# First layer: the stack transposes of the next unit behind both halves of the scores

## The chip, the core and the metric

The kernel runs on one core of one Trainium2 chip. The metric is the device time of one execution in microseconds, as the median of several runs; lower is better.

## The reference

A small network on x of 16 images, 16x16 positions, 96 channels, in three blocks, each added to its input. The first block, which the change touches, is an attention over shifted windows of 8x8 positions, 12 heads of 8 channels:

```python
xw = windows(roll(groupnorm(x), -4))               # 64 windows of 64 tokens
q, k, v = split(xw @ qkv_w.T + qb)                 # 12 heads each
qn, kn = q / max(norm(q), 1e-12), k / max(norm(k), 1e-12)
attn = softmax(qn @ kn.T * scale + bias + mask)    # 64 x 64 per head and window
x = x + unroll((attn @ v) @ proj_w.T + proj_b)
```

The second block is a banded causal attention (6 heads, 16 positions back), the third a mixture of 4 experts, of which the best 2 are used. The kernel must return all of it in float32.

## The kernel before, in words

The tokens are cut into 32 units of 128, two units (k = 0 and k = 1) to an image b; unit n is 2b + k. Each engine runs its own program in program order, and semaphores join them. The first layer is a software pipeline: in step n each engine does its part for several units at once. The functions are named by engine: `pe_step` for TensorE, `act_step` for ScalarE, `dve_step` for VectorE, `pool_step` for GpSimd. The middle steps run in a loop of fixed bodies, the first and last steps are written out, with the group norm and the expert weights' preparation between them. No planner orders the work: what stands in a step's function is the order on the engine.

A step of TensorE, in `pe_step`, has these parts:

- A, `pe_first_row_groups` (12 matmuls, L684): for half of the heads, the products of queries and keys of unit n, from `qkT`, into `score_banks[k]`. It waits for `qkT_ready`. Its last matmul raises `row_group_done`.
- T, `pe_stacks` (6 transposes, L664): the stacked queries and keys of unit n + 1 are turned into the bank `stackT_ps`. It waits for `stack_ready` and raises `stackT_ready`.
- B, `pe_second_row_groups` (12 matmuls, L684): the other heads of unit n. It waits for `row_group_done` and raises `scores_ready`. A and B have one line in the profile; they are told apart by their order.
- P, `pe_probs_transpose` (6 transposes, L717): the probabilities of unit n - 1.
- with k = 0 the projection to q, k and v of image b + 2 (L655), with k = 1 the transposes of an output (L744, L745).
- the shift, `pe_shift` (2 matmuls, L706): minus the row maximum is added to the scores of unit n. It waits for `negmax_ready`.
- the bias, `pe_bias` (L672): starts the scores of unit n + 1 in the other score bank. It waits for both copies of the transposed probabilities of unit n - 1.
- the values (48 matmuls, L735), and with k = 1 the output projection (L752).

ScalarE's step in order: with k = 1 the logarithm and the guess for a square root (L784, L786); L804, the copy of T's result to `qkT` for unit n + 1; with k = 0 its part of a stack (L824), with k = 1 two copies of values (L796, L797); L810, half of P's result to `probsT`; with k = 0 the squares of a new image (L778), with k = 1 two more value copies; the exponential of unit n (L816).

VectorE's step holds the row maximum L849 (`dve_max`, waits for `scores_ready`), the other half of P's result (L856), and around them the normalising of an image (L933), the residual (L916), and the division of an output (L899, L902), which stands at the end of the k = 0 step, just before the maximum of the k = 1 step. GpSimd writes the stacks three units ahead (`stack_ready`), in two buffers; SyncE has no part in this stage.

Of the kernel before, what the change touches and what calls it, by code (L numbers as in the profile page):

```python
# [603 lines left out]
def at_least(eng, semaphore, count):  # L604

    if not (isinstance(count, int) and count <= 0):
        eng.wait_ge(semaphore, count)


def window_attention(nc, sb, sem, s):  # L610
# [31 lines left out]
    def unit(n):  # L642
        return not isinstance(n, int) or 0 <= n < UNITS
# [4 lines left out]
    def pe_project(pe, b):  # L648

        if image(b):  # L650
            at_least(pe, q["xnT_ready"], b + 1)
            at_least(pe, q["qk_ready"], b)
            at_least(pe, q["v_ready"], b)
            for k in range(PER_IMAGE):
                last = pe.matmul(image_banks[:, k, 0:3 * C], xnT[:, k * P:(k + 1) * P], w_qkv[:], start=True, stop=True)  # L655
            last.then_inc(q["qkv_ready"], 1)

    def pe_stacks(pe, n, k):

        if unit(n):  # L660
            at_least(pe, q["stack_ready"], n + 1)
            st = stacks[k][:].rearrange("p h e -> p (h e)")
            for t in range(2 * TILES3):
                last = pe.transpose(stackT_ps[:, t * P:(t + 1) * P], st[:, t * P:(t + 1) * P], ident_h[:])  # L664
            last.then_inc(q["stackT_ready"], 1)

    def pe_bias(pe, n, k):

        if unit(n):
            at_least(pe, q["probsT_copied_a"], n - 1)  # L670
            at_least(pe, q["probsT_copied_b"], n - 1)
            pe.matmul(score_banks[k][:, 0, 0:half], s["twice_ident"][:], s["bias_h"][:], start=True, stop=False,  # L672
                      skip_group_check=True)

    def pe_products(pe, k, together):

        S, qT, kT = score_banks[k], qkT[k][:, 0:TILES3, :], qkT[k][:, TILES3:, :]
        for t in range(TILES3):
            for g in together:
                rows = slice(slot * g, slot * (g + 1))  # L680
                at = (t * 2 + g % 2) * KEYS
                for w in range(2):
                    here = slice(w * KEYS, (w + 1) * KEYS)
                    last = pe.matmul(S[here, g // 2, at:at + KEYS], qT[rows, t, here], kT[rows, t, here],  # L684
                                     start=g == 2 and t == 0, stop=True, skip_group_check=True)
        return last

    def pe_first_row_groups(pe, n, k):

        if unit(n):  # L690
            at_least(pe, q["qkT_ready"], n + 1)
            pe_products(pe, k, (0, 2)).then_inc(q["row_group_done"], 1)

    def pe_second_row_groups(pe, n, k):

        if unit(n):
            at_least(pe, q["row_group_done"], n + 1)
            pe_products(pe, k, (1, 3)).then_inc(q["scores_ready"], 1)

    def pe_shift(pe, n, k):  # L700

        if unit(n):
            at_least(pe, q["negmax_ready"], n + 1)
            for g2 in range(2):
                Sg = score_banks[k][:, g2, 0:half].rearrange("p (h j) -> p h j", j=KEYS)
                last = pe.matmul(Sg, ident_bf[:],  # L706
                                 negmax[:, g2 * heads // 2:(g2 + 1) * heads // 2, None].to_broadcast(
                                     [P, heads // 2, KEYS]), start=False, stop=True, skip_group_check=True)
            last.then_inc(q["shifted_ready"], 1)

    def pe_probs_transpose(pe, n, k):

        if unit(n):
            at_least(pe, q["probs_ready"], n + 1)
            for i in range(pairs):
                to = score_banks[k][:, i // TILES3, (i % TILES3) * P:(i % TILES3 + 1) * P]
                last = pe.transpose(to, probs[:, i * P:(i + 1) * P], ident)  # L717
            last.then_inc(q["probsT_ready"], 1)

    def pe_values(pe, n, b, k, buffer):  # L720

        if unit(n):
            at_least(pe, q["probsT_copied_a"], n + 1)
            at_least(pe, q["probsT_copied_b"], n + 1)
            at_least(pe, q["v_ready"], b + 1)
            if k == 0:
                at_least(pe, q["oT_copied"], b)
            else:
                at_least(pe, q["x_ready"], b)
            base = k * heads * vd  # L730
            for h2 in range(pairs):
                at = base + pair_of[h2] * 2 * vd
                for w in range(NQB):
                    rows = slice(w * QBLOCK, (w + 1) * QBLOCK)
                    last = pe.matmul(o_bank[rows, at:at + 2 * vd], probsT[:, h2, rows],  # L735
                                     vals[buffer][:, 2 * k + w // 2, pair_of[h2], :], start=True, stop=True)
            last.then_inc(q["pv_ready"], 1)

    def pe_output_transpose(pe, b):

        if image(b):
            at_least(pe, q["o_ready"], b + 1)
            quarters = o_bank[0:C, OT_AT:OT_AT + T].rearrange("c (i a t) -> c i a t", i=PER_IMAGE, a=4)
            pe.transpose(quarters[:, :, 1:3, :], o_tm[:, 0, :], perm[:, 2, :])  # L744
            pe.transpose(quarters[:, :, 0:4:3, :], o_tm[:, 1, :], perm[:, 3, :]).then_inc(q["oT_ready"], 1)  # L745

    def pe_output_project(pe, b):

        if image(b):
            at_least(pe, q["oT_copied"], b + 1)  # L750
            for i in range(PER_IMAGE):
                last = pe.matmul(o_bank[:, OT_AT + i * C:OT_AT + (i + 1) * C], oT[:, i * P:(i + 1) * P], w_proj[:],  # L752
                                 start=True, stop=True)
            last.then_inc(q["proj_out_ready"], 1)

    def pe_step(pe, b, k, third):
        n = 2 * b + k
        pe_first_row_groups(pe, n, k)
        pe_stacks(pe, n + 1, 1 - k)
        pe_second_row_groups(pe, n, k)  # L760
        pe_probs_transpose(pe, n - 1, 1 - k)
        if k == 0:
            pe_project(pe, b + 2)
        else:
            pe_output_transpose(pe, b - 1)
        pe_shift(pe, n, k)
        pe_bias(pe, n + 1, 1 - k)
        if k == 0:
            pe_values(pe, n - 1, b - 1, 1, (third - 1) % 3)
        else:  # L770
            pe_values(pe, n - 1, b, 0, third)
            pe_output_project(pe, b - 1)
# [182 lines left out]
    def pool_step(pool, b, k, third):  # L955
        n, to = 2 * b + k + 3, 1 - k
        stack, here = stacks[to], qk[:, to]
        if unit(n):
# [10 lines left out]
                                    ALU.subtract).then_inc(q["stack_ready"], 1)  # L969

    return {"pe": pe_step, "act": act_step, "dve": dve_step, "pool": pool_step, "normalise": dve_normalise, "q": q}


# [1091 lines left out]
```

## Time and profile before

| | us |
|---|---|
| median of three runs | 445.7 (442.88 to 446.43) |
| profiled execution | 443.36 |
| its span, first to last instruction | 441.5 |
| TensorE busy in the span | 399.6 (90%) |
| VectorE, ScalarE, GpSimd busy | 327.4, 328.4, 126.2 |
| mean granted clock of TensorE | 0.953 of full |

The first layer's steps run from about 32 us (the first scores) to about 160 us of the span; the second layer and the experts follow. A busy share is a mean over stages with different limits. Times of instructions are us from the span's start, in the timeline rows: start, duration, engine, line, operation, output and input, count, and in brackets the idle time of the engine before it and who ended it. PEld is TensorE's weight load, PE the matmul.

### The profile page before, as it was taken

The numbers are of one execution on the slowest core, as the hardware profiler recorded it, in microseconds if no ns is written. First come the engines' busy times: TensorE is split into PE (matmuls) and PEld (weight loads), VectorE is DVE, ScalarE is ACT, GpSimd is POOL, SyncE is SP. The second block draws the span as 40 slices with busy tenths as digits, with TensorE's granted clock in tenths as the row PEclk, the third lists the DMA queues.
The fourth block names the chain that finished last, engine by engine and source line by source line (L and its number), as shares of the span: only waits on it lengthen the run. The fifth ranks groups of instructions, "written<-read, shape, count | busy, mean of one in ns | idle before, by whom it ended". The sixth has DMA issues, their size and how long they took to land.

```text
span 441.5 us, 15598 instructions
## 1 busy us (share of the span) xinstructions
PE 399.6 (90%) x5902; PEld 296.8 (67%) x5902; DVE 327.4 (74%) x855; ACT 328.4 (74%) x776; POOL 126.2 (29%) x303
## 2 busy tenths in 40 slices
PE   4746899999999978999999988899989999999995
PEld 1434677767777656777777766678756777777773
DVE  2755888888888865778877886476687877777775
ACT  3445988888888746899999987467776777777773
POOL 7032343535444203334333336088020000000000
PEclk9965999999999997999999998589999999999999
DMA  7220000000000000000000000031002330321300
GB/s 211 64 72 2 4 3 4 0 0 0 0 0 0 2 4 0 4 3 0 0 0 0 0 0 4 1 97 48 1 18 76 91 89 1 89 64 28 89 18 18
DMA packets 7785, 12.22 MB, mean 28 GB/s; under 512 B 2099, under 2 KB 6601, under 8 KB 6982
## 3 DMA queue, kind: packets, MB, share of 16 engines
q1 hardware_dynamic: 7386, 11.60, 9.6%
q8 instruction: 22, 0.36, 0.3%
q0 software_dynamic: 96, 0.07, 0.2%
q10 hardware_dynamic: 268, 0.08, 0.1%
q14 instruction: 13, 0.11, 0.1%
HBM read 10.06 MB, written 1.68 MB: 27 GB/s over the span
## 4 chain that ended last, share of the span: by engine, by line
PE 60%; DVE 18%; ACT 14%; issue 5%; DMA 2%; ACTq 0%; DVEq 0%
PE image_banks L655 4%; PE score_banks L1652 4%; PE score_banks L1649 4%; PE score_banks L1650 4%; PE score_banks L1638 3%; PE score_banks L1639 3%; PE score_banks L1640 3%; PE bank L735 3%; PE score_banks L717 2%; ACT qkT L804 2%; PE bank L752 2%; PE image_banks L1102 2%; PE image_banks L1092 2%; PE image_banks L1623 2%; DVE sumsq L864 2%
## 5 line engine op out<-in xcount | busy, mean ns | idle before, releaser
L1801 DVE TENSOR_TENSOR hidden_lo<-hidden,hidden_hi 128x512 fp32r<-128x512 f32 x96 | 65.7, 686 | 20.2 <-ACT hidden_hi L1705 20.0
L1703 ACT ACTIVATE hidden<-score_banks 128x512 f32<-128x512 f32 x64 | 38.4, 600 | 23.0 <-PE score_banks L1640 17.4
L1652 PE MATMUL score_banks<-hidden_lo,w_hi 128*96 128x512 f32 x96 | 38.5, 401 | 2.3 <-DVE hidden_lo L1801 2.3
L1649 PE MATMUL score_banks<-hidden_hi,w_hi 128*96 128x512 f32 x96 | 38.7, 404 | 0.6 <-ACT hidden_hi L1705 0.6
L1650 PE MATMUL score_banks<-hidden_hi,w_lo 128*96 128x512 f32 x96 | 38.3, 399 | 0.0
L1705 ACT ACTIVATE hidden_hi<-score_banks 128x512 fp32r<-128x512 f32 x64 | 38.0, 594 | 0.0
L1299 POOL TENSOR_TENSOR stack<-qk,ones 128x192 f16<-128x192 f32 x32 | 16.2, 506 | 74.4 <-DVE qk L1254 70.0
L961 POOL TENSOR_TENSOR stack<-qk,ones 128x192 f16<-128x192 f32 x32 | 16.3, 510 | 71.9 <-DVE qk L890 71.3
L849 DVE TENSOR_REDUCE negmax<-score_banks 128x12 bf16<-128x768 f32 x32 | 30.5, 954 | 4.9 <-PE score_banks L684 4.7
L655 PE MATMUL image_banks<-w_qkv,xnT 128*128 128x288 f32 x64 | 21.7, 467 | 10.8 <-DVE xnT L933 10.8
L1703 ACT ACTIVATE hidden<-bank 128x512 f32<-128x512 f32 x32 | 19.2, 600 | 16.1 <-PE bank L1640 14.4
L804 ACT ACTIVATE qkT<-bank 128x768 f16<-128x768 f16 x32 | 25.7, 803 | 6.9 <-PE bank L664 6.9
L717 PE MATMUL score_banks<-perm,probs 128*128 128x128 f32 x192 | 28.6, 286 | 0.0
L816 ACT ACTIVATE probs<-score_banks 128x768 f32<-128x768 f32 x32 | 25.9, 810 | 2.0 <-PE score_banks L706 1.5
L1638 PE MATMUL score_banks<-moe_hi,w_hi 97*128 97x512 f32 (+1 forms) x64 | 26.7, 418 | 0.0
L1639 PE MATMUL score_banks<-moe_lo,w_hi 97*128 97x512 f32 (+1 forms) x64 | 25.9, 405 | 0.0
L1640 PE MATMUL score_banks<-moe_hi,w_lo 97*128 97x512 f32 (+1 forms) x64 | 25.5, 398 | 0.0
L1652 PEld LDWEIGHTS score_banks<-hidden_lo,w_hi 128*96 128x96 f32 x96 | 15.5, 162 | 12.3 <-DVE hidden_lo L1801 6.3
L1172 ACT ACTIVATE probs<-shifted,exp_scale 128x288 f32<-128x288 f32 x32 | 17.2, 538 | 8.6 <-DVE shifted L1207 7.7
L1714 POOL TENSOR_SCALAR moe_xn<-x_all,ln_mean,ln_rstd 128x96 f32<-128x96 f32 x24 | 22.5, 948 | 2.1 <-PE bank L1613 1.4
L1204 DVE TENSOR_REDUCE rowmax<-score_banks 128x6 f32<-128x288 f32 x32 | 14.6, 456 | 11.3 <-PE score_banks L1049 11.1
L735 PEld LDWEIGHTS bank<-vals,probsT 128*32 128x32 f32 x1536 | 16.7, 112 | 8.9 <-issue 7.2
(220 smaller groups left out, 1103.7 us busy)
## 6 DMA issues: line engine op xcount, KB each, us to landing
xT_all<-gate_scratch SPq DMA_DIRECT2D x8, 768.0 KB, 5.3
x_all<-in_x SPq DMA_DIRECT2D x4, 384.0 KB, 7.8
out<-moe_final SPq DMA_DIRECT2D x8, 192.0 KB, 2.0
w<-in_w SPq DMA_DIRECT2D x1, 579.0 KB
w<-in_w SPq DMA_DIRECT2D x1, 576.0 KB, 5.5
w_qkv<-in_w_qkv SPq DMA_DIRECT2D x2, 144.0 KB, 7.2
perm<-in_permutations SPq DMA_DIRECT2D x1, 256.0 KB, 2.7
bias_f<-col_scratch SPq DMA_DIRECT2D x8, 12.0 KB
```

Source lines behind the costliest of these rows:

```text
L655: last = pe.matmul(image_banks[:, k, 0:3 * C], xnT[:, k * P:(k + 1) * P], w_qkv[:], start=True, stop=True)
L717: last = pe.transpose(to, probs[:, i * P:(i + 1) * P], ident)
L804: nc.scalar.activation(qkT[k][:].rearrange("p t e -> p (t e)"), stackT_ps[:, 0:2 * TILES3 * P], ACT.Copy).then_inc(q["qkT_ready"], 1)
L1638: pe.matmul(h_bank[m % HBUF], w1_hi[:, w], xT_hi[:, c, :], start=True, stop=False)
L1639: pe.matmul(h_bank[m % HBUF], w1_hi[:, w], xT_lo[:, c, :], start=False, stop=False)
L1640: pe.matmul(h_bank[m % HBUF], w1_lo[:, w], xT_hi[:, c, :], start=False, stop=True).then_inc(q["hidden_ps"], 1)
L1649: pe.matmul(y, w2_hi[:, m, :], hidden_hi[m % HBUF][:], start=(i == 0), stop=False)
L1650: pe.matmul(y, w2_lo[:, m, :], hidden_hi[m % HBUF][:], start=False, stop=False)
L1652: last = pe.matmul(y, w2_hi[:, m, :], hidden_lo[m % HBUF][:], start=False, stop=(i == HC - 1))
L1703: nc.scalar.activation(hidden[m % 2][:], h_bank[m % HBUF], ACT.Gelu)
L1705: nc.scalar.activation(hidden_hi[m % HBUF][:], h_bank[m % HBUF], ACT.Gelu).then_inc(q["hidden_hi"], 1)
L1801: v.tensor_tensor(hidden_lo[m % HBUF][:], hidden[m % 2][:], hidden_hi[m % HBUF][:], ALU.subtract).then_inc(q["hidden_lo"], 1)
```

## The change

Only TensorE's order in the first layer's step: the call of `pe_stacks` moves from between the two halves of the scores to behind the second half. The order was A, T, B, P; it is A, B, T, P. No instruction, wait, buffer or semaphore is added or taken away, and the other engines' programs are the same.

```diff
--- before.py
+++ after.py
@@ -756,8 +756,8 @@
     def pe_step(pe, b, k, third):
         n = 2 * b + k
         pe_first_row_groups(pe, n, k)
+        pe_second_row_groups(pe, n, k)
         pe_stacks(pe, n + 1, 1 - k)
-        pe_second_row_groups(pe, n, k)
         pe_probs_transpose(pe, n - 1, 1 - k)
         if k == 0:
             pe_project(pe, b + 2)
```

## Rows read from the trace of the kernel before

**Rows 1.** The page, part 1: busy us and share of the span.
```profile
PE 399.6 (90%) x5902; PEld 296.8 (67%) x5902; DVE 327.4 (74%) x855; ACT 328.4 (74%) x776; POOL 126.2 (29%) x303
```

**Rows 2.** Windows of one step each (start:end, length, busy times, clock); then two starts.
```profile
138.56:142.24 3.68, 3.68 (x92) 2.78 (x92) 2.73 (x8) 2.79 (x6) 3.35 (x10) 1.00 0.00 0
...
134.53:138.56 4.03, 3.88 (x101) 2.76 (x93) 3.76 (x12) 3.67 (x10) 0.03 (x1) 1.00 0.00 0
...
65.03 0.17 PEld L684 LDWEIGHTS score_banks<-qkT 32*64 32x64 f16 x12
...
142.24 0.17 PEld L684 LDWEIGHTS score_banks<-qkT 32*64 32x64 f16 x12
```

**Rows 3.** Waits, 62 to 142 us: who waited for whom, total, times, longest.
```profile
ACT qkT L804 <- PE bank L664: 4.1, 11, 0.4
...
PEld score_banks L672 <- ACT probsT L810: 4.9, 10, 0.5
...
DVE negmax L849 <- PE score_banks L684: 3.3, 8, 0.4
```

**Rows 4.** Timeline of unit 26, an even one (k = 0), A at 138.56.
```profile
138.56 0.17 PEld L684 LDWEIGHTS score_banks<-qkT 32*64 32x64 f16 x12
...
139.33 0.81 ACT L804 ACTIVATE qkT<-bank 128x768 f16<-128x768 f16 x1 [0.36 <-PE bank L664]
...
139.56 0.96 DVE L849 TENSOR_REDUCE negmax<-score_banks 128x12 bf16<-128x768 f32 x1 [0.41 <-PE score_banks L684]
...
140.35 0.49 ACT L810 ACTIVATE probsT<-score_banks 128x384 f32<-128x384 f32 x1
...
141.28 0.10 PEld L672 LDWEIGHTS score_banks<-bias_h,twice_ident 128*128 128x128 f16 x1
```

**Rows 5.** Timeline of unit 25, an odd one (k = 1), A at 134.53.
```profile
134.53 0.17 PEld L684 LDWEIGHTS score_banks<-qkT 32*64 32x64 f16 x12
...
134.74 0.34 PEld L664 LDWEIGHTS bank<-ident_h,stack 128*128 128x128 f16 x6
...
135.18 0.17 PEld L684 LDWEIGHTS score_banks<-qkT 32*64 32x64 f16 x12
...
135.25 0.24 ACT L786 ACTIVATE guess<-log_sum 128x48 f32<-128x48 f32 x1
...
135.40 0.79 ACT L804 ACTIVATE qkT<-bank 128x768 f16<-128x768 f16 x1
...
135.53 0.96 DVE L849 TENSOR_REDUCE negmax<-score_banks 128x12 bf16<-128x768 f32 x1
...
136.54 0.11 PEld L706 LDWEIGHTS score_banks<-negmax,ident_bf 128*128 128x128 bf16 x2 [0.30 <-DVE negmax L849]
...
136.60 0.49 ACT L810 ACTIVATE probsT<-score_banks 128x384 f32<-128x384 f32 x1
...
137.14 0.10 PEld L672 LDWEIGHTS score_banks<-bias_h,twice_ident 128*128 128x128 f16 x1 [0.49 <-ACT probsT L810]
```

**Rows 6.** Timeline of unit 31, whose halves stand back to back; weight loads.
```profile
157.57 0.17 PEld L684 LDWEIGHTS score_banks<-qkT 32*64 32x64 f16 x12
...
157.93 0.17 PEld L684 LDWEIGHTS score_banks<-qkT 32*64 32x64 f16 x12 [0.19 <-PE score_banks L684]
...
158.15 0.64 PEld L717 LDWEIGHTS score_banks<-perm,probs 128*128 128x128 f32 x6
```

**Rows 7.** Timeline of unit 28: the shift.
```profile
148.65 0.11 PEld L706 LDWEIGHTS score_banks<-negmax,ident_bf 128*128 128x128 bf16 x2 [0.87 <-DVE negmax L849]
```

**Rows 8.** Timeline of units 3 and 5.
```profile
52.01 0.10 PEld L672 LDWEIGHTS score_banks<-bias_h,twice_ident 128*128 128x128 f16 x1 [1.59 <-ACT probsT L810]
...
57.32 0.17 PEld L684 LDWEIGHTS score_banks<-qkT 32*64 32x64 f16 x12
...
58.08 0.81 ACT L804 ACTIVATE qkT<-bank 128x768 f16<-128x768 f16 x1
```

**Rows 9.** Timeline of unit 30: the bias matmul.
```profile
156.75 0.10 PEld L672 LDWEIGHTS score_banks<-bias_h,twice_ident 128*128 128x128 f16 x1 [0.41 <-ACT probsT L810]
```

**Rows 10.** A window behind the hand-over to the second layer.
```profile
174.00:178.00 4.00, 4.00 (x66) 3.30 (x66) 1.85 (x9) 2.50 (x8) 1.24 (x3) 0.50 0.02 4
```

## The prediction

> **What bounds the kernel now.** The first view is the page's line of engine totals: TensorE is busy for 90% of the span [rows 1], so the question is whether the first layer's share of that is TensorE's own work or waiting. The windows answer it for two neighbouring steps. In a step with k = 0 (an even unit) TensorE is busy 3.68 us out of 3.68; in a step with k = 1 (an odd unit) it is busy 3.88 out of 4.03, at the full granted clock [rows 2]. The same pair repeats: the first scores of unit 7 start at 65.03, those of unit 27 at 142.24, so ten images take 77.21 us, 7.72 each. The table of waits then names who waits for whom in that stretch [rows 3]: ScalarE's copy L804 waits for the stack transposes once an image (11 times, 4.1 us), TensorE's bias matmul L672 waits for ScalarE's copy L810 once an image (10 times, 4.9 us), VectorE's maximum L849 waits for the scores eight times, 3.3 us. I then read the two kinds of step in the timeline. I write A for the first half of the scores, B for the second half, T for the six stack transposes, P for the six transposes of probabilities, and count from the start of A.
>
> Even step [rows 4]: A 0, T about 0.22, then B and P; L804 starts at 0.77 with ScalarE idle 0.36 before it, so T releases it, 0.55 to 0.56 after T's start; L849 at 1.00 after 0.41 idle; L810 at 1.79; the bias matmul at 2.72 with no wait; next A at 3.68. TensorE alone sets this step.
>
> Odd step [rows 5]: A 0, T 0.21, B 0.65; L804 starts at 0.87. No idle is shown in front of it, because L786 stands there (0.72 to 0.96): the new square root's guess on ScalarE holds it, not T, which would have let it go at 0.21 + 0.56 = 0.77. L849 starts at 1.00 with no idle shown: VectorE was busy until then, though B is older. The shift L706 waits 0.30 for it and starts at 2.01. L810 runs 2.07 to 2.56, and the bias matmul at 2.61 has waited 0.49 for it. All that follows on TensorE hangs on this, up to the next A at 4.03. So the odd step is set by ScalarE: L804, two value copies, L810, one behind the other.
>
> **The change part by part.** It removes nothing and adds no instruction. Three things move.
>
> *B goes in front of T and meets its own wait.* B waits for the semaphore that A's last matmul raises. Today T's 0.44 us of issue (0.65 - 0.21) covers this. The trace shows the uncovered case once: unit 31 has no next unit, so A and B stand back to back. B's weight load starts at 157.93 against A at 157.57, 0.36 later, with 0.19 idle before it and A named as the releaser, and P follows 0.22 after B [rows 6]. Covered, what stood behind A started after 0.21. So each step of TensorE's own becomes longer by w = 0.36 - 0.21 = 0.15. A's instructions are twelve equal small matmuls everywhere, so I take this row; the ends are 0, if the load were to run ahead, and 0.22, if the wait cost another half as much. No gain can come of w itself, since the order before had no idle there to remove.
>
> The Trainium skill ("TensorE: Matmul & The Clock Gate", The mechanism) says that a weight load is pulled ahead of matmuls in flight when its row group differs. A and B use different row groups, so by that rule alone B's loads would hide and w would be near 0. The row above speaks against it where a semaphore wait stands between.
>
> *T starts later.* Its new start is 0.36 + 0.21 = 0.57, against 0.21, so L804 may start at 0.57 + 0.56 = 1.13. Even step: 1.13 against 0.77, L810 then ends near 1.79 + 0.36 + 0.49 = 2.64, and the bias matmul stands at 2.72 + 0.15 = 2.87: 0.23 are left, so nothing is exposed, and the even step costs w alone, 0.15. If that cover were gone, each even step would pay up to 0.21 more. Odd step: L804 goes from 0.87 to 1.13. ScalarE has no idle between it and L810, so bias, values, output projection and the next A all move by 0.26. The 0.15 of w lies beside this, inside the 0.30 and 0.49 of waiting, and isn't added. P moves by 0.15 in both, from 0.87 to about 1.02 (0.22 behind B). Its readers don't notice: L810 of the even step starts 0.92 after P today, and 1.02 + 0.92 = 1.94 is before the 2.15 that L804 allows. The stacks for T are ready two steps ahead, so GpSimd and SyncE aren't touched.
>
> *B's end comes earlier,* by 0.65 - 0.36 = 0.29. In the even step L849 may start at 0.71, but the shift stands behind the projection and doesn't wait for it. In the odd step VectorE isn't free before 1.00. So this is worth nothing where the pattern repeats. It is worth something in units 29 and 30, which have no projection or square root of a later image: there the bias matmul waits 0.41 for L810 [rows 9], which can't come earlier because P moves back by 0.15; the two nearly cancel, and I book -0.10 for both together.
>
> **The sum.** Even units 6 to 26: 11 x 0.15 = 1.65. Odd units 7 to 25: 10 x 0.26 = 2.60. Units 4 and 5: unit 4 is held by other work. In unit 5 L804 starts at 58.08, 0.76 after A, so T already holds it, and the whole 0.36 shows [rows 8]. Unit 3: TensorE waits 1.59 for ScalarE [rows 8], which splits an expert weight there, so 0. Units 1 and 2: 0.10 and 0.15, an estimate by the same two kinds. Units 27 and 28: the shift of unit 28 waits 0.87 for VectorE [rows 7], which is in a piece of statistics that no moved step feeds; it swallows the 0.26 and 0.15, so 0. Last units -0.10. Total 1.65 + 2.60 + 0.36 + 0.25 - 0.10 = 4.76, call it 4.8. The image goes from 7.72 to 8.13.
>
> The profiled execution took 443.36 (span 441.5, and 1.9 around it): it becomes 448.1. It lies below the median of the three timed runs, 445.7, which spread from 442.88 to 446.43. I lay the 4.8 on the mean of all four times, 444.6, and forecast **449.4**, 1.1% more. With w at 0 the same sum has no even term, and an odd term of 0.42 + 0.56 - 0.87 = 0.11, in all about +1.2; with w at 0.22 it is 11 x 0.22 + 10 x 0.33 + 0.43 + 0.3 - 0.1 = +6.4.
>
> **The rivals.** (a) *The wait doesn't show:* B's loads pass A's tail and w is 0. Only the odd term 0.11 is left, +1.2, 445.8. For it: one row only shows the uncovered case, at the end of the layer. Against it: that row names the releaser. Chance 0.12. (b) *ScalarE catches up in the odd step:* L804 may overlap what stands before and behind it more than I count, so that odd steps pay w only: 21 x 0.15 + 0.36 + 0.15 = +3.7, 448.3. For it: starts on ScalarE already overlap by up to 0.1. Against it: bias waits for the end of that chain in each odd step. Chance 0.14. (c) *The earlier scores win, and it ends faster:* the place is B, L849, the shift. If the maximum were what every step's next work hangs on, each of 21 steps would gain 0.29 and pay 0.15, -2.9, 441.7. It decides from the point where VectorE is idle before L849 and TensorE idle before the shift in the same step. For it: L849 waited for scores eight times and the shift waited each odd step. Against it: the two never fall in the same step in the repeating part; the idle of L849 is in even steps, the shift's wait in odd ones. Chance 0.06. (d) *The clock:* T and P now stand next to each other, and a stage that is 5 us later meets the drops elsewhere. The profile has the granted clock at 1.00, the 2.4 GHz level, in this layer's repeating part [rows 2], and at 0.50, the 1.2 GHz level, in 174 to 178, behind the hand-over to the second layer [rows 10]. A lost stretch of this kind costs up to half its 4 us, here 2 more: 451.4, or it could be given back. Chance 0.08.
>
> The Trainium skill (the same page, Part 4: PE-mode transpose) says that transposes don't count as work for the clock gate. By that, a longer run of them side by side would speak for (d). The steps of this trace hold the full clock with the same transposes in each image, so I give it no more.
>
> **How the numbers follow.** Forecast 0.60, (a) 0.12, (b) 0.14, (c) 0.06, (d) 0.08. The range takes in (a), (b), (d) and both ends of w (up to 444.6 + 6.4 = 451.0), and medians that lie a little over a microsecond from the mean, as that of before does: 445.5 to 452.3; (c) and the tails are left out. 1% (4.4 us) is about what a measurement of this kernel can tell from no change. The forecast stands just over this line: of its 0.60 I put 0.37 above and 0.23 within; (d) and a part of (b) go above, (a) and the rest of (b) within. That makes slower 0.37 + 0.08 + 0.04 = 0.49, within 1% 0.23 + 0.12 + 0.10 = 0.45, faster 0.06.
>
> **What the changed profile would show.** B's weight load 0.36 after A in every step, with the idle time put to A itself. T at 0.57. L804 at 1.13 in both kinds of step, with T now its releaser in the odd ones too, so some 22 waits in place of 11 in that stretch. L849 with less idle in even steps and at the same 1.00 in odd ones. The shift's wait in odd steps 0.15 in place of 0.30, with the same start, and the bias matmul's wait for L810 near 0.49 + 0.26 = 0.75 there and none in even ones. Steps of 3.83 and 4.29. Wrong would be: a B that follows A in less than 0.3 (a), odd steps of 4.18 (b), shifts that start earlier than 2.0 in odd steps (c), granted clock under 1.00 inside the layer (d).

## The result and the profile after

The changed kernel takes 447.69 us (median of 20 runs, 443.85 to 451.29), the kernel before 443.61 in the same series (20 runs, 439.74 to 448.20). The ratio is 1.0076, 95% interval 1.0049 to 1.0103: slower, by 3.4 us (0.0076 x 443.6), between 2.2 and 4.6. Ratios and intervals here leave out the slow runs, those more than 1.5% above the fastest of their kernel, while the medians hold all of them, whose ratio is 1.0092.

The page of the changed kernel, engine totals and the line of the granted clock by slices:

```profile
PE 392.8 (89%) x5902; PEld 293.5 (66%) x5902; DVE 328.3 (74%) x855; ACT 326.3 (74%) x776; POOL 126.1 (28%) x303
...
PEclk9999999999999999999999999599999999999999
```

The span grew only from 441.5 to 443.2 us, and the clock line shows why this one execution can't be laid beside the timed runs: it stands at 9 in every slice but one, at 5, where the profiled run of before has slices at 6, 5 and 7 in the first 180 us and at 8, 5 and 8 later. That slice lies behind the second layer; this is the window of the changed kernel from 262 to 300 us, with a granted clock of 0.87, where the same window of the kernel before had 0.78:

```profile
262.00:300.00 38.00, 30.38 (x380) 24.00 (x380) 24.63 (x88) 24.61 (x59) 19.46 (x27) 0.87 0.12 32
```

So I compare the first layer step by step from 48 us on, where the clock is 1.00 in both. The start of the first scores of a unit (weight load L684) is at 65.18 for unit 7 and 145.11 for unit 27: ten images take 79.93 us, against 77.21 before [rows 2], 2.72 more:

```profile
65.18 0.17 PEld L684 LDWEIGHTS score_banks<-qkT 32*64 32x64 f16 x12
...
145.11 0.17 PEld L684 LDWEIGHTS score_banks<-qkT 32*64 32x64 f16 x12
```

From unit 3 (48.18, before 48.30) to unit 31 (160.25, before 157.57) it is 112.07 against 109.27, 2.80 more, inside the interval of the timed runs. In units 1 and 2 the clock differs (0.63 from 34 to 48 us before, 1.00 after), so they can't be compared. From unit 31 to the end the changed kernel takes 0.98 less (282.95 against 283.93); with that and 0.12 less ahead of unit 3 the 2.80 become the 1.7 of the span.

The waits from 62 to 147 us of the changed kernel (who waited for whom, total us, times, longest), which answer to [rows 3]:

```profile
ACT qkT L804 <- PE bank L664: 12.7, 22, 1.0
PEld score_banks L672 <- ACT probsT L810: 8.5, 10, 0.8
...
PEld score_banks L684 <- PE score_banks L684: 3.9, 21, 0.2
...
PEld score_banks L706 <- DVE negmax L849: 2.1, 10, 0.2
```

L804 now waits for the stack transposes in 22 steps where it did in 11, and TensorE's wait for L810 grew from 4.9 to 8.5 us in ten steps. B's wait for A is new: 21 times, 3.9 us. The shift's wait for the maximum is 2.1 us, 0.21 each where it was 0.30. That L849 no longer stands in the list for the even steps goes with its earlier start there.

Timeline of the changed kernel, unit 24, an even step, which answers to [rows 4]:

```profile
133.45 0.17 PEld L684 LDWEIGHTS score_banks<-qkT 32*64 32x64 f16 x12
...
133.81 0.17 PEld L684 LDWEIGHTS score_banks<-qkT 32*64 32x64 f16 x12 [0.19 <-PE score_banks L684]
...
134.03 0.34 PEld L664 LDWEIGHTS bank<-ident_h,stack 128*128 128x128 f16 x6
...
134.16 0.96 DVE L849 TENSOR_REDUCE negmax<-score_banks 128x12 bf16<-128x768 f32 x1
...
134.32 0.64 PEld L717 LDWEIGHTS score_banks<-perm,probs 128*128 128x128 f32 x6
...
134.58 0.81 ACT L804 ACTIVATE qkT<-bank 128x768 f16<-128x768 f16 x1 [0.99 <-PE bank L664]
...
136.18 0.10 PEld L672 LDWEIGHTS score_banks<-bias_h,twice_ident 128*128 128x128 f16 x1
```

From A: B at 0.36, T at 0.58, P at 0.87, L804 at 1.13, the bias matmul at 2.73 with no wait, and the next A (137.13) at 3.68. Before, the bias matmul stood at 2.72 and the next A at 3.68. The even step is no longer than it was. T starts 0.36 later than before, but P follows T's start after 0.29 and stands where it stood, 0.87 behind A. L849 starts at 0.71, not 1.00, and the shift behind the projection doesn't use it.

Timeline of the changed kernel, unit 25, an odd step, which answers to [rows 5]:

```profile
137.13 0.17 PEld L684 LDWEIGHTS score_banks<-qkT 32*64 32x64 f16 x12
...
137.49 0.17 PEld L684 LDWEIGHTS score_banks<-qkT 32*64 32x64 f16 x12 [0.19 <-PE score_banks L684]
...
137.71 0.34 PEld L664 LDWEIGHTS bank<-ident_h,stack 128*128 128x128 f16 x6
...
138.00 0.64 PEld L717 LDWEIGHTS score_banks<-perm,probs 128*128 128x128 f32 x6
138.06 0.95 DVE L849 TENSOR_REDUCE negmax<-score_banks 128x12 bf16<-128x768 f32 x1
...
138.26 0.81 ACT L804 ACTIVATE qkT<-bank 128x768 f16<-128x768 f16 x1 [0.18 <-PE bank L664]
...
139.05 0.11 PEld L706 LDWEIGHTS score_banks<-negmax,ident_bf 128*128 128x128 bf16 x2 [0.21 <-DVE negmax L849]
...
139.47 0.49 ACT L810 ACTIVATE probsT<-score_banks 128x384 f32<-128x384 f32 x1
...
140.01 0.10 PEld L672 LDWEIGHTS score_banks<-bias_h,twice_ident 128*128 128x128 f16 x1 [0.85 <-ACT probsT L810]
...
141.43 0.17 PEld L684 LDWEIGHTS score_banks<-qkT 32*64 32x64 f16 x12
```

From A: L804 at 1.13 with T as its releaser, L810 at 2.34, the bias matmul at 2.88 after 0.85 of waiting, the next A at 4.30 (4.30 to 4.33 in the ten odd steps). In [rows 5] these were 0.87, 2.07, 2.61 and 4.03. The whole chain moved by 0.26 to 0.27. The maximum L849 starts at 0.93, not 1.00, and the shift at 1.92, not 2.01; nothing came of it, since the bias matmul behind the shift waits for L810.

### The profile page after: what moved, and what is told of

Its sections match the earlier page's. It is cut to its first block, busy times and chain, and to the rows that moved or that the text cites. A ratio compares the mean times of both kernels' runs of the same rounds, so it can differ in the third digit from the quotient of the medians.

```text
span 443.2 us, 15598 instructions
## 1 busy us (share of the span) xinstructions
PE 392.8 (89%) x5902; PEld 293.5 (66%) x5902; DVE 328.3 (74%) x855; ACT 326.3 (74%) x776; POOL 126.1 (28%) x303
## 4 chain that ended last, share of the span: by engine, by line
PE 63%; DVE 15%; ACT 11%; issue 7%; DMA 2%; ACTq 0%; DVEq 0%
PE image_banks L655 4%; PE score_banks L1652 4%; PE score_banks L1649 4%; PE score_banks L1650 4%; PE bank L735 4%; PE score_banks L684 3%; PE score_banks L1638 3%; PE score_banks L1640 3%; PE score_banks L1639 3%; PE bank L664 3%; PE score_banks L717 2%; PE bank L752 2%; PE image_banks L1102 2%; PE image_banks L1092 2%; PE score_banks L1049 2%
## 5 line engine op out<-in xcount | busy, mean ns | idle before, releaser
L804 ACT ACTIVATE qkT<-bank 128x768 f16<-128x768 f16 x32 | 25.9, 808 | 17.2 <-PE bank L664 17.2
L849 DVE TENSOR_REDUCE negmax<-score_banks 128x12 bf16<-128x768 f32 x32 | 30.4, 949 | 1.3 <-PE score_banks L684 0.2
L717 PE MATMUL score_banks<-perm,probs 128*128 128x128 f32 x192 | 27.1, 279 | 0.0
```

## The experiments

All times are against the kernel before, run on the same chip in the same series. "Ten images" is the distance between the first scores of unit 7 and of unit 27 in the profiled execution; 77.21 us before, 79.93 after the change.

| run | even step | odd step | ten images | time ratio (95%) |
|---|---|---|---|---|
| the change | 3.68 | 4.31 | 79.93 | 1.0076 (1.0049 to 1.0103) |
| even steps only | 3.68 | 4.04 | 77.18 | 0.9998 (0.9953 to 1.0042) |
| odd steps only | 3.67 | 4.31 | 79.90 | 1.0096 (1.0063 to 1.0128) |
| stacks first | 3.82 | 4.08 | 78.94 | 1.0076 (1.0028 to 1.0124) |
| L810 first, old order | 3.68 | 4.03 | 77.15 | 0.9957 (0.9916 to 0.9998) |
| the change, L810 first | 3.67 | 3.96 | 76.38 | 0.9986 (0.9947 to 1.0025) |
| the same again | 3.68 | 3.96 | 76.41 | 0.9951 (0.9913 to 0.9990) |
| projection between | see text | | 76.70 | 1.0003 (0.9966 to 1.0040) |
| the same, L810 first | see text | | 76.75 | 0.9995 (0.9954 to 1.0037) |
| all three | see text | | 75.91 | 0.9950 (0.9914 to 0.9986) |

**The change in even steps alone, and in odd steps alone.**

```diff
         pe_first_row_groups(pe, n, k)
-        pe_stacks(pe, n + 1, 1 - k)
-        pe_second_row_groups(pe, n, k)
+        if k == 0:
+            pe_second_row_groups(pe, n, k)
+            pe_stacks(pe, n + 1, 1 - k)
+        else:
+            pe_stacks(pe, n + 1, 1 - k)
+            pe_second_row_groups(pe, n, k)
```

and the same with `k == 1`.

> The change in even steps (k = 0) alone; odd steps keep the old order. Theory 1 (the odd step pays through ScalarE's copy L804, the even step pays nothing because the probability transposes P follow the stack transposes T 0.29 us after their start and not 0.44): even and odd steps stay at 3.68 and 4.03 to 4.06 us, ten images at 77.2 us from unit 7 to unit 27, time within 0.3 us of the kernel before. Rival (each step pays the 0.15 us of B's wait): even steps 3.83, ten images 78.7, time +1.7 us.

> The change in odd steps (k = 1) alone. Theory 1: odd steps 4.30 to 4.33 us with L804 released by the stack transposes, even steps 3.68, ten images 79.9 us, the whole cost of the change (+3 us). Rival (each step pays 0.15): odd steps 4.18, ten images 78.7, +1.7 us.

In even steps alone the change costs nothing: 77.18 us for ten images, steps of 3.68 and 4.04. In odd steps alone it costs all: 79.90, steps of 3.67 and 4.31, and a ratio whose interval starts at 1.0063, above the 1.0038 of the rival. That each step pays for B's wait is refuted.

**What B's wait costs by itself.** T goes to the front of the step, behind the wait that A had:

```diff
+        pe_stacks(pe, n + 1, 1 - k)
         pe_first_row_groups(pe, n, k)
-        pe_stacks(pe, n + 1, 1 - k)
         pe_second_row_groups(pe, n, k)
```

with `at_least(pe, q["qkT_ready"], n)` added in `pe_stacks`.

> The order T, A, B, P in all steps, T behind the wait that A had: B meets its own wait as in the change (0.36 us behind A), but T is early and P stands behind B, not T. It measures B's wait by itself. Theory 1: the even step shows it, 0.44 + 0.36 + 0.22 in front of P in place of 0.21 + 0.44 + 0.22, so 3.83 us; the odd step hides it behind its wait for ScalarE, 4.03 to 4.06; ten images 78.7 us, time +1.6 us. If the wait is hidden everywhere (the even step cheap for another reason than that P follows T closely): 3.68 and 77.2. If it costs in both kinds of step: 3.83, 4.18 and 80.2.

Timeline of this kernel, weight loads of an odd step (L665 is T, L685 A and B, L718 P):

```profile
130.83 0.34 PEld L665 LDWEIGHTS bank<-ident_h,stack 128*128 128x128 f16 x6
...
131.27 0.17 PEld L685 LDWEIGHTS score_banks<-qkT 32*64 32x64 f16 x12
...
131.63 0.17 PEld L685 LDWEIGHTS score_banks<-qkT 32*64 32x64 f16 x12 [0.19 <-PE score_banks L685]
...
131.85 0.64 PEld L718 LDWEIGHTS score_banks<-perm,probs 128*128 128x128 f32 x6
```

A follows T's start after 0.44, B follows A after 0.36 with 0.19 of idle, P follows B after 0.22. The even step is 3.82, that is 0.14 longer, the odd step 4.08, 0.04 longer, ten images 78.94, 1.7 more than before. (The timed ratio says 3.4 us, from 1.2 to 5.5; the timing is too wide to tell this from the change, the steps do.) So B's wait is real and costs an even step 0.15 when nothing offsets it. What offset it in the change is the order T, P. In the kernel before (A, T, B, P) the way from A to P is 0.21 + 0.44 + 0.22 = 0.87; in the change (A, B, T, P) it is 0.36 + 0.22 + 0.29 = 0.87. A half of the scores behind T starts 0.44 after T's start in the kernel before and in the odd steps of this run (0.53 to 0.54 in its even steps, where T stands behind the output projection), P in the same place after 0.29 to 0.30. Why the two differ, the runs don't show.

**What the odd step hangs on.** On ScalarE, in odd steps, L810 moves ahead of the first two value copies:

```diff
         if k == 0:
             act_stacks(act, n + 3, b + 1, 1)
-        else:
-            act_values(act, b + 2, ahead, 0)
         act_copy_probs(act, n - 1, 1 - k)
+        if k == 1:
+            act_values(act, b + 2, ahead, 0)
```

> The kernel before with one move on ScalarE in odd steps: the copy of the transposed probabilities L810 stands in front of the first two value copies (L796, L797), not behind them. Theory 1 (the chain on ScalarE sets the odd step): L810 goes from 2.07 to about 1.80, the bias matmul from 2.61 to about 2.35 where the shift holds it, the odd step from 4.03 to about 3.77, the even step stays 3.68, ten images about 74.6, time -2.9 us. Rival (the odd step is set by VectorE or by TensorE's own order): 4.03 stays, within 0.3 us.

My expectation failed. Ten images take 77.15 us, the odd step stays at 4.03. (The time ratio of 0.9957 has an interval that reaches to 0.9998, though the steps show no gain of this size: a ratio 0.4% under 1 is by itself no proof of a faster kernel here.) Timeline of this kernel, unit 25, A at 136.59:

```profile
138.37 0.49 ACT L810 ACTIVATE probsT<-score_banks 128x384 f32<-128x384 f32 x1
138.46 0.55 DVE L856 TENSOR_TENSOR probsT<-score_banks,key_factor 128x384 f32<-128x384 f32 x1
138.60 0.11 PEld L706 LDWEIGHTS score_banks<-negmax,ident_bf 128*128 128x128 bf16 x2 [0.30 <-DVE negmax L849]
...
139.12 0.10 PEld L672 LDWEIGHTS score_banks<-bias_h,twice_ident 128*128 128x128 f16 x1 [0.41 <-ACT probsT L810]
```

L810 went to 1.78, as expected, and ends at 138.86. The bias matmul starts 0.26 after that, at 2.53, though the row still names L810. Of the two copies that it waits for, VectorE's L856 ends last, at 139.01, 0.11 before it. In this row alone there is a rival: the shift's two matmuls, which stand ahead of it on TensorE, start at 138.60 and take 0.50, so they end at 139.10. Units at the ends of the layer, where the pattern is another, tell the two apart. This is unit 30 of the changed kernel:

```profile
158.68 0.50 PE L706 MATMUL score_banks<-negmax,ident_bf 128*128 128x384 bf16 x2
158.75 0.56 DVE L856 TENSOR_TENSOR probsT<-score_banks,key_factor 128x384 f32<-128x384 f32 x1
158.80 0.48 ACT L810 ACTIVATE probsT<-score_banks 128x384 f32<-128x384 f32 x1
...
159.43 0.10 PEld L672 LDWEIGHTS score_banks<-bias_h,twice_ident 128*128 128x128 f16 x1 [0.64 <-ACT probsT L810]
159.46 0.32 PE L672 MATMUL score_banks<-bias_h,twice_ident 128*128 128x384 f16 x1 [0.28 <-DVE probsT L856]
```

The shift had ended 0.25 before the bias matmul's weight load there and 0.17 before it in unit 29; in unit 4 of the kernel before the load starts 0.07 ahead of the shift's end. L856 had ended 0.11 to 0.12 before it each time, and in units 29 and 30 the matmul's own row names L856. So L856 is the second hold, and it stood 0.08 behind the first (2.53 for 2.61). Even these 0.08 don't arrive: the values matmuls start at 2.86, against 2.88 in the kernel before, since the bias matmul is followed by them after 0.33 here and after 0.27 there. Why, the runs don't show.

**The change with that move.** The same ScalarE edit on the changed kernel tests whether the late L804 costs only by pushing L810.

> The change, and with it the move of the run before: in odd steps ScalarE copies the transposed probabilities (L810) ahead of the first two value copies. The late L804 then reaches the bias matmul only through L810, at 1.13 + 0.81 = 1.94 to 2.44 in the step. Theory (the whole cost of the change is L804 pushing L810 past what else holds the bias matmul, VectorE's L856 at about 2.42 with the matmul at 2.53): odd steps back at 4.03 to 4.07, even steps 3.68, ten images 77.2 to 77.6 in place of 79.9, time within 0.5 us of the kernel before. Rival (the stall is of TensorE's own order, B's wait and the late T): odd steps stay at 4.30, ten images 79.9, +3 us.

> The change together with L810 ahead of the value copies once more, for its time against the kernel before: steps of 3.68 and 3.96 us again, ten images 76.4, by which it should be 0.8 us (0.2%) faster than before, less than one interval of the timing tells; the rival that the change costs something outside the repeating part would show as a ratio over 1.

Timeline of this kernel, unit 25:

```profile
134.41 0.17 PEld L684 LDWEIGHTS score_banks<-qkT 32*64 32x64 f16 x12
...
135.34 0.95 DVE L849 TENSOR_REDUCE negmax<-score_banks 128x12 bf16<-128x768 f32 x1
135.53 0.81 ACT L804 ACTIVATE qkT<-bank 128x768 f16<-128x768 f16 x1 [0.17 <-PE bank L664]
...
136.20 0.55 DVE L856 TENSOR_TENSOR probsT<-score_banks,key_factor 128x384 f32<-128x384 f32 x1
136.24 0.48 ACT L810 ACTIVATE probsT<-score_banks 128x384 f32<-128x384 f32 x1
...
136.87 0.10 PEld L672 LDWEIGHTS score_banks<-bias_h,twice_ident 128*128 128x128 f16 x1 [0.42 <-ACT probsT L810]
...
138.37 0.17 PEld L684 LDWEIGHTS score_banks<-qkT 32*64 32x64 f16 x12
```

L804 is as late as in the change (1.12), B and T stand where they do there, and the odd step is 3.96: shorter than in the kernel before. That settles the place of the cost. The rival (TensorE's own order) would have left 4.30. It is even 0.07 under 4.03, which I had not expected: the maximum starts at 0.93, so that L856 and the bias matmul, now held by it, come at 1.79 and 2.46. Ten images take 76.38 and 76.41 us, 0.8 less than before. The two timings are 0.9986 and 0.9951; the first interval takes in 1, the second ends at 0.9990.

**A cover for B's wait.** In even steps the output projection that ended the odd step before goes between the halves, and T behind B:

```diff
         pe_first_row_groups(pe, n, k)
-        pe_stacks(pe, n + 1, 1 - k)
-        pe_second_row_groups(pe, n, k)
+        if k == 0:
+            pe_output_project(pe, b - 2)
+            pe_second_row_groups(pe, n, k)
+            pe_stacks(pe, n + 1, 1 - k)
+        else:
+            pe_stacks(pe, n + 1, 1 - k)
+            pe_second_row_groups(pe, n, k)
...
             pe_values(pe, n - 1, b, 0, third)
-            pe_output_project(pe, b - 1)
```

> Even steps in the order A, output projection, B, T, P: the output projection that ended the odd step before (0.61 us of issue, input long ready) stands between the halves and covers B's wait, and P follows T. Odd steps keep A, T, B, P. Theory 1 (B's wait costs 0.15 uncovered, P behind T saves 0.15): both halves of that count, so an image gains 0.15: ten images 75.7 us, time about -1.6 us. Rival (P behind T saves nothing by itself, or the later maximum holds the shift): 77.2 or more, same time or slower.

> The run with the projection between the halves, and ScalarE's L810 ahead of the value copies in odd steps as well. Odd steps are held by VectorE's L856 just under the hold of ScalarE, so this adds nothing where the pattern repeats (ten images as without it, 75.7 by theory 1), and time as that run within 0.5 us.

Timeline of the first of the two, unit 24, and its waits from 62 to 142 us:

```profile
129.99 0.17 PEld L684 LDWEIGHTS score_banks<-qkT 32*64 32x64 f16 x12
...
130.20 0.52 PEld L752 LDWEIGHTS bank<-w_proj,oT 128*128 128x128 f32 x4
...
130.82 0.17 PEld L684 LDWEIGHTS score_banks<-qkT 32*64 32x64 f16 x12
...
131.03 0.34 PEld L664 LDWEIGHTS bank<-ident_h,stack 128*128 128x128 f16 x6
...
131.33 0.64 PEld L717 LDWEIGHTS score_banks<-perm,probs 128*128 128x128 f32 x6
```

```profile
PEld score_banks L684 <- issue: 1.1, 3, 0.4
```

B follows the projection with no wait, T follows B after 0.21, P follows T after 0.30. The steps are 4.15 and 3.42 with the projection counted in the even one, 7.57 an image, 0.15 less than 7.72, as expected. But at three places in ten images (units 9, 15 and 21, every third image, which is the length of the loop body) the odd step is 3.74 to 3.77, 0.33 longer, and A waits there with "issue" as the cause. So 1.5 of gain is less 1.0 of loss: 76.70. In the kernel before the same steps are 4.03 to 4.04, no longer than the others. The move of L810 adds nothing to it (76.75), as expected. Both are the same as before in time.

**All three.** The change's order in every step, the projection between the halves in even ones, L810 first in odd ones.

> The change's order in odd steps (A, B, T, P), A, output projection, B, T, P in even steps, and L810 ahead of the value copies in odd steps. By what the runs showed, an odd step gains 0.07 us where the maximum starts 0.92 and not 1.00 behind A, an even step 0.15, and each turn of the loop of three images costs 0.33 once, where the projection no longer stands at its end: ten images 77.2 - 10 x 0.22 + 3 x 0.33 = 76.0 us, time about -1.2 us. If the turn of the loop eats it all, 77.0 and no change.

Ten images take 75.91 us, steps of 4.15 and 3.35, at the loop's turn 3.65 to 3.68. The ratio is 0.9950 (0.9914 to 0.9986), that of the second timing of the change with L810 first. By their steps both are faster than the kernel before, by 1.3 and 0.8 us in ten images. The timing agrees with it but doesn't prove it: one of the three intervals takes in 1, and the run with L810 first in the old order had 0.9957 with unchanged steps. Which of the two is the better one it doesn't settle either.

## Why the prediction was right, and which step was not

**The odd step: right.** L804 was to start at 1.13 and the step to be 4.29; it is 1.13 and 4.30. The bias matmul's wait for L810 is 0.85, booked at about 0.75. The runs with the change in one kind of step, and with L810 moved, show that this is the whole cost and that it goes through L810.

**The wait of B: right in size, wrong in the sum.** 0.36 behind A stands in every step, read from one row [rows 6]. But "the even step costs w alone, 0.15" failed: the measured term is 0, and P, which was to move from 0.87 to 1.02, stayed at 0.87. I took from the trace how long it is from A to what follows (0.21), from B to P (0.22), and moved T's 0.44 to its new place unchanged. Those 0.44 were the time from T to B, not T's own. With P behind it the same six transposes take 0.29. A price read as a distance between two starts belongs to the pair, and the change made new pairs: A-B, B-T and T-P. I had looked up the first two only. The page of the Trainium skill that I cited ("TensorE: Matmul & The Clock Gate", The mechanism) says that a weight load is pulled ahead of matmuls in flight when its row group doesn't conflict or when it goes to the background weight buffer. B's loads, which have other row groups than A, were not pulled ahead behind their semaphore wait: they start 0.36 behind A, in every step. Behind T, whose matmuls end 0.51 after its start in the profile, P's load starts at 0.29 and a half of the scores at 0.44, both ahead of that end; the rule of the Trainium skill doesn't tell the one from the other.

**The size.** 11 x 0.15 = 1.65 of the 4.76 was not there, a third of the sum. Units 4 and 5 gave 0.29 (unit 5 took 4.33 in place of 4.04), booked at 0.36. Units 27 and 28 gave 0.28 - 0.15 = 0.13, booked at 0. Units 29 and 30 gave -0.26 and -0.06, booked at -0.10 together, and not by the way I described: P didn't move back, and their bias matmul had hung on VectorE's L856 (it started 0.11 behind L856's end and 0.26 behind L810's), which came 0.08 earlier with the earlier maximum. Of the 0.26 about 0.18 isn't the change's: in that one step of the profiled kernel before, the values matmuls took 0.78, and 0.60 after; with L810 first in the old order, step 29 is 4.06, not the 4.22 of that kernel. Without the 0.25 for units 1 and 2, which can't be compared, the sum is 4.76 - 1.65 - 0.25 = 2.86, and the trace shows 2.80 from unit 3 on. That the two come within 0.06 is in part luck: units 6 to 26 gave 2.73 for the 2.60 of the odd ones, units 4 and 5 gave 0.07 less than booked, units 27 to 30 gave 0.09 more back, and unit 3 became 0.03 shorter. The timed runs say 3.4, from 2.2 to 4.6; the 4.8 forecast lies just above this. So the result fell within 1%, which I had given 0.45, and not over it, 0.49. That the measured median fell in the range of 445.5 to 452.3 says little of the mechanism, as the range took in every rival but (c).

**The rivals.** (a), no visible wait, is refuted by the rows of every step; that the even steps cost nothing, as it said, has another cause. (b), odd steps that pay w only, is refuted by 4.30 in place of 4.18, and by the run in odd steps alone, though its +3.7 came nearer to the measured 3.4 than my 4.8 did. (c), earlier scores that win, did not happen in the change, but its sign was there: the shift starts at 1.92 in odd steps, before 2.0, and the maximum 0.07 earlier. I had excluded this because I took VectorE as busy until 1.00 and B as older. That was misread: L902 ends at 1.02 before and 1.01 after, and the maximum starts at 0.93 after, ahead of that end. In the kernel before B held it, as in the even steps, where L849 starts 1.00 behind A with B as its releaser [rows 4]. Once L810 is out of the way this gives 0.07 a step. (d), the clock: nothing was lost in the layer, where T and P stand side by side in every step and the granted clock is 1.00 from 48 to 147 us. The 0.98 that the profiled run took less behind unit 31 goes with the higher clock there (0.87 for 0.78 from 262 to 300 us). Whether this follows from the change can't be told: the mean granted clock varies from 0.949 to 0.987 among the runs of the kernel before alone.

**The level.** I laid the sum on a mean of 444.6 for the kernel before; with 20 runs its median is 443.6. The forecast 449.4 was 1.7 above the 447.7 measured: 1.0 of it is the level, 0.7 the difference (4.8 forecast, 4.1 between the two medians).

## What to carry to other kernels

When an operation is moved on TensorE, price the new neighbours, not the operation: look in the trace for each new pair of what stands before and behind it, and say so where a pair is not there. Follow what the moved operation releases on the other engines to the first instruction with no idle before it; a chain that has no slack there, as L804 to L810 to the bias matmul, passes on the whole delay (0.26 at L804 came out as 0.27 at the next A). And where one engine's hold on a step is removed, look how far behind the next one stands before counting on a gain: here it was 0.08 us at the bias matmul and 0.02 us at the values behind it.

## What the runs showed of the hardware

- Behind six 128x128 float16 transposes, a float32 128x128 weight load (P) started 0.29 to 0.30 us after their start, the first of the 32-row loads of the scores only after 0.44 (0.53 to 0.54 in the run with the stacks first where T followed the output projection), in the kernel before, the changed one and the runs.
- A matmul group that waits for a semaphore raised by the group just ahead of it started 0.36 us after that group, where other work behind the same group started after 0.21: 0.15 us more, with 0.19 us shown as idle, for a wait on one's own engine.
- With the output projection moved out of the end of the loop body, the turn of the loop on TensorE cost 0.33 us each time, shown as "issue"; with it in place the same steps were no longer than others. Which part of the turn this is, the runs don't show.
- The bias matmul waits for two copies. Its weight load started 0.05 us behind the end of ScalarE's copy where that held it, and 0.11 to 0.12 us behind the end of VectorE's where that did; the load's row named ScalarE's in the odd steps of either kind.
